# Counting the slots and PSUM banks of a state-space scan through all units of a batch

## The edit

Slot and bank are functions of the place in a ring that runs through the eight units of a batch (128 states, 512 steps): the place modulo three. `i` is the unit's number in its batch, 0 to 7. `turned_free` and `bank_free` look back from that place, at most three.

```diff
-        def bank(j):
-            return 1 if j == SUB - 1 else j % 3
-        def turned_slot(n):
-            return 1 if n == NS - 1 else n % 3
-        def turned_free(n):
+        RING_S, RING_J = NC * 2 * NS, NC * 2 * SUB
+        def slot_of(at, ring):
+            return at % ring % 3
+        def back_to_same(at, ring):
             back = 1
-            while turned_slot((n - back) % NS) != turned_slot(n):
+            while back < 3 and slot_of(at - back, ring) != slot_of(at, ring):
                 back += 1
-            return (n - back + 1) * DT + HELD_BX
-        def bank_free(j):
-            back = 1
-            while bank((j - back) % SUB) != bank(j):
-                back += 1
-            return j - back + 1 + HELD_H
+            return back
+        def bank(i, j):
+            return slot_of(i * SUB + j, RING_J)
+        def turned_slot(i, n):
+            return slot_of(i * NS + n, RING_S)
+        def turned_free(i, n):
+            return (n - back_to_same(i * NS + n, RING_S) + 1) * DT + HELD_BX
+        def bank_free(i, j):
+            return j - back_to_same(i * SUB + j, RING_J) + 1 + HELD_H
...
-                        body(b, c, d, (b * NC + c) * 2 + d)
+                        body(c * 2 + d, b, c, d, (b * NC + c) * 2 + d)
...
-                    act.wait_ge(bx_mm, f * SUB + turned_free(n + 1 if n + 1 < NS else NS))
-                    spread_b(dn, at)
+                    act.wait_ge(bx_mm, f * SUB + turned_free(i, n + 1))
+                    spread_b(i + (n + 1) // NS, dn, at)
...
-                pe.wait_ge(h_ok, f * SUB + bank_free(j))
+                pe.wait_ge(h_ok, f * SUB + bank_free(i, j))
```

More of the change, by code:

```diff
@@ L555, in decay, with spread_b @@
                                ).then_inc(da_ok, 1)
-            def spread_b(d, n):
+            def spread_b(i, d, n):
                 for j in range(JT):
-                    last = act.activation(dBxT[turned_slot(n)][:, j, :], dtxT[d][:, j, :], ACT.Copy,
+                    last = act.activation(dBxT[turned_slot(i, n)][:, j, :], dtxT[d][:, j, :], ACT.Copy,
                                           scale=bt[d][:, j, NS + n:NS + n + 1])
@@ L589, in _, with unit @@
             act.wait_ge(fr_out, 14)
-            spread_b(0, 0)
-            def unit(b, c, d, f):
+            spread_b(0, 0, 0)
+            def unit(i, b, c, d, f):
                 o, g, first = 1 - d, f + 1, f * FR_ALL + FR_BEGIN
@@ L707, in _, with scan @@
                 conv_out(1, 1, m, 14 + m)
-            def scan(d, f, n, m):
+            def scan(i, d, f, n, m):
                 j = n * DT + m
@@ L717, in scan, with unit @@
                 r = slice(None) if d == 0 else slice(None, None, -1)
-                dve.tensor_tensor_scan(hh[n % 2][:, m, r], dA[n % 2][:, m, r], bx[bank(j)][:, r],
+                dve.tensor_tensor_scan(hh[n % 2][:, m, r], dA[n % 2][:, m, r], bx[bank(i, j)][:, r],
                                        state[:, d, n, m:m + 1], ALU.mult, ALU.add).then_inc(h_ok, 1)
-            def unit(b, c, d, f):
+            def unit(i, b, c, d, f):
                 o, g = 1 - d, f + 1
@@ L726, in unit @@
                     for m in range(DT):
-                        scan(d, f, n, m)
+                        scan(i, d, f, n, m)
                         at = n * DT + m
                         if at in AT_DT:
-                            i = AT_DT.index(at)
-                            relu(o, g, i, first + FR_DT + i)
+                            t = AT_DT.index(at)
+                            relu(o, g, t, first + FR_DT + t)
                         if at in AT_NEXT:
-                            i = AT_NEXT.index(at)
-                            conv_out(d, f + 2, i, first + FR_NEXT + i)
+                            t = AT_NEXT.index(at)
+                            conv_out(d, f + 2, t, first + FR_NEXT + t)
                         if at in AT_TURN:
-                            i = AT_TURN.index(at)
-                            turned_out(o, i, first + FR_TURN + i)
+                            t = AT_TURN.index(at)
+                            turned_out(o, t, first + FR_TURN + t)
                     if n == 8:
@@ L802, in _, with inject @@
                 conv(1, 14 + m, 1, m)
-            def inject(d, f, j):
+            def inject(i, d, f, j):
                 n, m = j // DT, j % DT
@@ L807, in inject @@
                     pe.wait_ge(bd_ok, f * NS + n + 1)
-                pe.wait_ge(h_ok, f * SUB + bank_free(j))
+                pe.wait_ge(h_ok, f * SUB + bank_free(i, j))
                 for t in range(JT):
-                    last = pe.transpose(bx[bank(j)][:, t * P:(t + 1) * P], dBxT[turned_slot(n)][:, t, m * P:(m + 1) * P],
-                                        k["ident"][:, :])
+                    last = pe.transpose(bx[bank(i, j)][:, t * P:(t + 1) * P],
+                                        dBxT[turned_slot(i, n)][:, t, m * P:(m + 1) * P], k["ident"][:, :])
                 last.then_inc(bx_mm, 1)
@@ L852, in unit @@
                         turn_dtx(g, t, first + FR_TURN + t)
-                    inject(d, f, j)
+                    inject(i, d, f, j)
                     for a in adds.get(j, []):
```

## The program it belongs to

```python
def _ssm_scan(x, dt, A, Bm, Cm, D, z):
    def step(h, inp):
        x_t, dt_t, B_t, C_t = inp
        dA = jnp.exp(dt_t[:, :, None] * A[None])
        h = dA * h + (dt_t * x_t)[:, :, None] * B_t[:, None, :]
        y = jnp.einsum('bdn,bn->bd', h, C_t) + D * x_t
        return (h, y)
    ...
y_fwd = _branch(x_in, z, fwd_conv_w, ...)
y_bwd = _branch(x_flip, z_flip, bwd_conv_w, ...)[:, ::-1, :]
```

## The kernel as it stood

| | |
|---|---|
| median of 3 runs | 4223.39 us |
| lowest and highest run | 4215.06 and 4226.87 us |
| the profiled execution's span | 4222.2 us |
| busy in the whole span: PE, DVE, ACT, POOL | 3401.3, 2787.7, 2464.7, 1886.3 us |
| busy in 300 to 1000 us, within the scan stage: PE, DVE, ACT, POOL (mean of 100 us) | 79.38, 87.93, 89.16, 87.73 us |
| scans `scan_hh` (L718) | 1024, 1252.4 us busy |
| idle before those scans, all of the stage | 213.9 us |

### Profiler output for the unedited kernel

One profiled execution on the slowest core, in us unless ns is written; L12 is line 12 of the kernel. 1 busy time (PEld: TensorE's weight loads), 2 busy tenths in 40 slices (PEclk: granted clock), 3 DMA queues, 4 the chain that ended last, 5 costly groups with the idle time before them and its releaser, 6 DMA issues. The chain is left out here.

```text
span 4222.2 us, 69815 instructions
## 1 busy us (share of the span) xinstructions
PE 3401.3 (81%) x22940; PEld 2121.0 (50%) x22940; DVE 2787.7 (66%) x4369; ACT 2464.7 (58%) x3860; POOL 1886.3 (45%) x1761
## 2 busy tenths in 40 slices
PE   8567878878788787885876999999999976599980
PEld 4146666666666666664553333333333335366660
DVE  3258888888888888886764777777777727100105
ACT  3268888888888888884220555665566552122110
POOL 1048888888888888885541000010001015200006
PEclk9679999999999999998995999999999996799995
DMA  6533333333333333334634001011001025122205
GB/s 204 156 101 91 91 91 91 91 91 91 92 91 89 93 91 89 91 93 183 236 119 120 9 19 19 7 19 22 17 9 19 9 64 189 34 83 83 83 31 188
DMA packets 158040, 357.64 MB, mean 85 GB/s; under 512 B 20931, under 2 KB 65974, under 8 KB 143216
## 3 DMA queue, kind: packets, MB, share of 16 engines
q1 hardware_dynamic: 125392, 266.42, 22.8%
q0 software_dynamic: 16784, 52.10, 3.5%
q10 hardware_dynamic: 15504, 34.61, 2.2%
HBM read 253.24 MB, written 102.26 MB: 84 GB/s over the span
## 5 line engine op out<-in xcount | busy, mean ns | idle before, releaser
L506 POOL TENSOR_TENSOR scan_hC<-scan_hh,scan_cbc 128x512 f32<-128x512 f32 x1024 | 1382.8, 1379 | 160.1 <-DVE scan_hh L718 101.4
L718 DVE TENSOR_TENSOR_SCAN scan_hh<-scan_dA,scan_state,scan_bx 128x512 f32<-128x512 f32 x1024 | 1252.4, 1264 | 213.9 <-PE scan_bx L810 99.5
L810 PE MATMUL scan_bx<-kept_ident,scan_dBxT 128*128 128x128 f32 x4096 | 677.3, 292 | 197.5 <-DVE scan_hh L718 133.5
L1561 PE MATMUL attend_s<-attend_kt,attend_qt 32*128 32x512 f32 (+3 forms) x2560 | 793.7, 609 | 33.9 <-DMA attend_qt<-attend_zero 27.6
L559 ACT ACTIVATE scan_dBxT<-scan_dtxT,scan_bt 128x512 f32<-128x512 f32 x1028 | 655.7, 711 | 81.6 <-PE scan_bx L810 81.4
L820 PE MATMUL scan_acc<-kept_ident,scan_hC 128*128 128x128 f32 x4128 | 656.8, 287 | 56.1 <-ACT scan_uu L568 29.3
L810 PEld LDWEIGHTS scan_bx<-kept_ident,scan_dBxT 128*128 128x128 f32 x4096 | 502.4, 150 | 389.7 <-DVE scan_hh L718 232.1
L554 ACT ACTIVATE scan_dA<-scan_dt,scan_an 128x512 f32<-128x512 f32 x1028 | 660.9, 712 | 29.1 <-DVE scan_hh L718 29.1
L1582 PE MATMUL attend_s<-attend_qt,attend_kt 32*128 32x512 f32 (+3 forms) x2560 | 635.7, 581 | 17.9 <-POOL attend_pb L1438 14.6
L1472 DVE TENSOR_REDUCE attend_mx<-attend_s 128x1 f32<-128x512 f32 x768 | 494.5, 686 | 197.0 <-PE attend_s L1561 195.8
L1532 ACT ACTIVATE attend_pb<-attend_s 128x1024 f32<-128x1024 f32 x384 | 390.8, 1024 | 279.1 <-PE attend_s L1582 279.1
(11 more groups left out here) (207 smaller groups left out, 3675.1 us busy)
## 6 DMA issues: line engine op xcount, KB each, us to landing
scan_xs<-scratch_xin SPq DMA_DIRECT2D x288, 256.0 KB, 6.2
scan_cbc<-scratch_crows SPq DMA_DIRECT2D x64, 1024.0 KB, 4.8
scratch_y<-scan_uu ACTq DMA_DIRECT2D x17, 1024.0 KB
scratch_xin<-proj_out_x SPq DMA_DIRECT2D x8, 1024.0 KB
scratch_sz<-proj_out_z SPq DMA_DIRECT2D x8, 1024.0 KB
scratch_exp_in<-proj_cleared SPq DMA_DIRECT2D x8, 1024.0 KB, 8.4
mix_yf<-scratch_y SPq DMA_DIRECT2D x8, 1024.0 KB, 6.6
mix_yb<-scratch_y SPq DMA_DIRECT2D x8, 1024.0 KB, 9.5
```

What stands on the lines that cost most here:

```text
L506: pool.tensor_tensor(hC[n % 2][:, m, :], h[:, m, :], rows, ALU.mult).then_inc(hc_ok, 1)
L718: dve.tensor_tensor_scan(hh[n % 2][:, m, r], dA[n % 2][:, m, r], bx[bank(j)][:, r], state[:, d, n, m:m + 1], ALU.mult, ALU.add).then_inc(h ...
L810: last = pe.transpose(bx[bank(j)][:, t * P:(t + 1) * P], dBxT[turned_slot(n)][:, t, m * P:(m + 1) * P], k["ident"][:, :])
L1561: pe.matmul(s1[v % S1][:, 0:w], qt[n % SETS][rows, t * P:(t + 1) * P], kt_[n % SETS][rows, c * C:c * C + w], start=True, stop=True).then_i ...
```

## Measured

Change in run time: -1.9%.

| | before | after |
|---|---|---|
| median | 4222.40 us | 4143.09 us |
| lowest and highest run | 4215.06 and 4226.87 us | 4136.21 and 4151.58 us |
| span of the profiled execution | 4222.2 us | 4141.4 us |
| first to last scan, starts | 257.9 to 1944.9 us | 255.8 to 1863.8 us |
| idle before the scans | 213.9 us | 140.3 us |

The ratio is 0.9814, with a 95% interval of 0.9801 to 0.9826. The kernel is faster by 79.3 us; the forecast was 48 us, with a range of 27 to 71 us. Nearly all of it lies in the scan stage: from the first scan to the last it was 1687.0 us and is 1608.0 us, 79.0 of the 80.8 us between the two profiled executions.

The account below looks back on a forecast made before the run. The scan stage's length was taken to be set by stalls that all engines share, none being far ahead. A gain of 3.2 us in each of 15 changes of unit, 48 us, gave 4175 us, range 4152 to 4196 us.

Parts of the forecast that it names:

- this wait and its chain: At each change of unit, ScalarE's copy waits for turn 63, standing 4.73 us; PE then stands 2.29 us, VectorE's first scan 2.55 us.
- VectorE gets back 3.2 us: At one change of unit in the scan stage VectorE gains 3.2 us, at another 2.1 us; 3.2 us taken for all 15.
- part of its lead is lost where it waits for VectorE again: ScalarE, 4.4 us earlier after a change of unit, loses part of that where it next waits for VectorE.
- VectorE's waits for ScalarE's decays: VectorE's later waits for scan_dA, 48.7 us in the scan stage, get shorter because ScalarE is 4.4 us earlier.
- the bank that turn 63, the last of a unit, took only two turns back: At the unit's end turn 63 waits for a bank taken two turns before; the change makes it three turns back.
- The forecast's way to a slower kernel: A busier PE gets a lower clock all through the scan stage and turns hold up VectorE: about 4240 us; chance of slower 0.02.

## Afterwards

### Why the forecast named the cause and was too small

The main cause is one wait. At the end of each unit ScalarE waited for the last of the 64 turns before it wrote the slot for the next unit's first state, though that slot's own readers had ended three states earlier. With this wait alone put right, and slots and banks left as they were, the kernel took 4154.99 us, a ratio of 0.9836, where the whole change reached 0.9814: 69 of the 79 us. The forecast named this wait and its chain (turn 63, ScalarE's copy, turn 0, the first scan).

- "VectorE gets back 3.2 us" at one change of unit and 2.1 us at another: by the starts of the scans, the last state and the first one together are 2.9 us shorter in the mean. This term was about right in size, though 3.2 us is the larger of the two values read, and one of the 15 changes, that of the batch, gave VectorE's first scan nothing (3.8 us of wait before, 4.2 us after).
- The step that failed is "part of its lead is lost where it waits for VectorE again", by which ScalarE's lead was counted at nothing. ScalarE kept the lead up to the third state (state 2), where it empties the sum of the unit before and TensorE, with the turns for VectorE behind it, stands until that is done. States 1 to 3 are 2.2 us shorter in each unit, state 2 alone 1.7 us. So the term is 5.2 us in the mean of 15 changes, 78 us, and not 3.2 us and 48 us. When four copies on ScalarE, 2.18 us together, made it late again at the end of each unit of the changed kernel, the time rose by 28 us, state 2 went from 4.87 to 6.67 us, and the change of unit stayed without a gap. The same copies after state 10 cost nothing that could be measured (ratio 0.9814 both times).
- Nor was the lead lost in waits of ScalarE for VectorE's scans: these were 29.1 us in the stage before and are 30.1 us. The forecast looked for the lead in VectorE's waits for ScalarE's decays (`scan_dA`). They read 48.7 us before and 28.8 us after. But at scans 15 and 18 of the units, where nearly all of them lie, VectorE's idle time of whatever cause went only from 44.7 to 40.1 us, so for most of that fall the profile only names another engine for the same wait.
- The profile before had the right sum. VectorE stood 3.2 us at one change of unit and 1.2 us before scan 12 of that unit, and 2.1 and 2.3 us at the next unit: 4.4 us both times, close to ScalarE's wait of 4.7 us. (Two further units came to 4.8 and 5.0 us, all the others to 4.0 to 4.4 us.) What varied from unit to unit was only where one delay was paid. The forecast priced the first place and left out the second.
- The forecast also named the bank that turn 63, the last of a unit, took only two turns back. Counting the banks through, with slots and wait as before, brought 10 us (ratio 0.9976). It shortened the change of unit by 1.2 us. In twelve units TensorE's clock then fell before scan 12 (in one of them to 0.57 from 475 to 479 us), its adds and turns there took 0.9 to 1.3 us more, and VectorE's waits at the two places came to 4.6 to 5.2 us; in the two units where the clock stayed at 1.00 they came to 3.6 us. By these units it was the clock that took the gain back; no run changed the clock by itself.
- The slot of state 15, also two states back, is worth about 9 us: with the wait alone put right ScalarE still waits 8.9 us for turns, and none with the whole change. The intervals of the two times overlap and the banks changed too, so this is read from the trace and not shown by a run of its own.
- The forecast's way to a slower kernel, a lower clock from a busier TensorE, did not come: the granted clock was 0.94 from 360 to 1940 us before, and 0.95 from 360 to 1860 us after.

### What to carry to other kernels

When a stall is traced to an engine that waits where it need not, ask how long that engine then stays late and where others next need it, and add up the waits there too; the wait of the late engine itself (here 81.4 us in the stage) was nearer to the gain than the gap that it opened first. Look for slack before pricing a lead: here ScalarE's time was free eleven states into a unit, and paid nearly one for one (28 of 33 us) before the third. A rule for a buffer's number and a rule for its wait should come from one function, since a slip between them can cost time with nothing else to point at it.

### What the runs showed of the hardware

The same gap did not bring the same clock. Before the change TensorE's row of waits at one change of unit (1.25 and 2.29 us) was followed by a granted clock of 0.50 to 0.52, the 1.2 GHz level, from 465 to 471 us, and at the next one with the same two waits it stayed at 1.00. The stretches of TensorE in the kernel before, first those of the one unit, then of the other (us, busy, granted clock, DMA share, GB/s):

```profile
465.00:468.00 3.00, 2.23 (x11) 0.50 0.10 16
468.00:471.00 3.00, 3.00 (x16) 0.52 0.94 337
...
571.00:574.00 3.00, 2.24 (x21) 1.00 0.00 0
574.00:577.00 3.00, 1.89 (x18) 1.00 0.99 344
```

The Trainium skill says in "TensorE: Matmul & The Clock Gate", Part 1, that a gate sets the array's clock by how busy it has been of late. These rows agree in kind, since the fall here follows waits of TensorE; they also show that one wait's length does not tell whether the clock falls. A clock at half at the change of unit did not lengthen these units (105.5 us from first scan to first scan with it, 106.1 us without), as the slower turns cost VectorE 1.1 us there and as much less at scan 12. A fall at scan 12 did cost: in the kernel with the banks alone counted through, VectorE waited 2.7 us there at a clock of 1.00 and 2.9 to 3.4 us at the lower one.
